# Two transformer blocks on one window-attention tile: QKV bias as a weight row, rotation from PSUM, full-height relative-position products, reordered loads and table work

## The edit

Four things are changed.

1. The bias of queries and keys becomes a 65th row of the second QKV weight, against a row of ones in the activations; the bias loads and adds go. DVE does both halves of the sine and the cosine of the rotation straight from PSUM, and POOL does none. In block 1 the high and low parts are also read from PSUM.
2. The relative-position products contract over 128 rows, of which 64 are zero. Both V products of block 1 are put behind relative blocks 1 and 3, and two dummy matmuls behind each of blocks 0, 2, 4 and 5. V has another bank.
3. Loads: the constants go on ACT's queue, ahead of the first QKV weight; SP waits for x to land before it issues the rest; POOL clears two tiles first and issues its three loads later.
4. `padding_table_low` on DVE moves from ahead of the first `normalise` of block 0 to behind `split_tokens` of block 0, and POOL's `split_tables` goes ahead of the split of block 1's first perceptron weight. Dummies: 14 for 10 at the start, 2 for 0 ahead of block 0's QKV.

```diff
--- before
+++ after
@@ -52,8 +52,8 @@
-WARM = {"load": (10, 0), "qkv": (0, 1), "stack": (8, 0), "second": (0, 0), "scores": (0, 6), 
-        "rel": (0, 0), "first": (0, 0), "maxima": (2, 1), "rows": (1, 1), "next_maxima": (0, 0), "first_exp": (0, 0),
+WARM = {"load": (14, 0), "qkv": (2, 1), "stack": (8, 0), "second": (0, 0), "scores": (0, 6), 
+        "rel": (0, 2), "first": (0, 0), "maxima": (2, 1), "rows": (1, 1), "next_maxima": (0, 0), "first_exp": (0, 0),
         "next_rows": (1, 1), "last_maxima": (0, 1), "values": (0, 1), "last_rows": (0, 0), "next_scores": (1, 0),
@@ -99,8 +99,7 @@
         pad_limit, pad_score, key_scale = (consts[:, AT["pad"].start + k:AT["pad"].start + k + 1] for k in range(3))
-        WQ0, WQ1 = each("WQ0", [P, 3 * C]), each("WQ1", [C1, 3 * C])
-        b_qkv = each("b_qkv", [P, 3 * C])
+        WQ0, WQ1 = each("WQ0", [P, 3 * C]), each("WQ1", [C1 + 1, 3 * C])
         WP = each("WP", [P, 2, C])
@@ -112,7 +111,7 @@
         RWf = sb("RWf", [ST, 2 * WS, RB])
-        RW = sb("RW", [ST, 2 * WS, RB], F32R)
+        RW = sb("RW", [P, 2 * WS, RB], F32R)
         PADf = sb("PADf", [P, NH, PW])
@@ -190,7 +188,7 @@
-        XT_BANK, QK_BANK, V_BANK = ((0, 7), (3, 5)), (1, 2), 5
+        XT_BANK, QK_BANK, V_BANK = ((0, 7), (3, 5)), (1, 2), 7
         STACK_BANKS = ((4, 5, 6), (7, 0, 1))
@@ -239,6 +237,10 @@
+        def queries_keys(l, t, keys):
+
+            return heads((bank[QK_BANK[t]] if l else QKR[:, t, :])[:, C * keys:C * keys + C])
+
         def rel_parts(ap):
@@ -252,6 +254,7 @@
         N_REL = len(REL_BANKS)
+        VALUES_AFTER = (1, 3)
@@ -279,13 +282,12 @@
             load("x", X0[:], d["x"])
-            load("consts", consts[:], d["consts"])
+            sp.wait_ge(in_["x"], 16)
             load("ones", ONEf[:], d["one"])
...
                     load("wq1", WQ0[l][:], d["wqkv1"][0:P])
-                    load("wq1", WQ1[l][:], d["wqkv1"][P:C])
-                    load("bq1", b_qkv[l][:], d["bqkv1"].broadcast_to([P, 3 * C]))
+                    load("wq1", WQ1[l][:], d["wqkv1"][P:C + 1])
                     load("rw", RWf[:], d["rw"])
@@ -327,30 +329,25 @@
-            def queries_keys(l, t):
-                dve.wait_ge(qk_mm, 2 * l + t + 1)
-                if l == 0 and t == 0:
-                    dve.wait_ge(in_["bq0"], 16)
-                elif t == 0:
-                    dve.wait_ge(in_["bq1"], 16)
-                v.tensor_tensor(QK[l][:, t, :], bank[QK_BANK[t]][:, 0:2 * C], b_qkv[l][:, 0:2 * C], ALU.add)\
-                    .then_inc(qk_done, 1)
-
             def rotate(t):
-                dve.wait_ge(qk_done, t + 1)
-                v.tensor_tensor(heads(QKC[:, t, :]), heads(QK[0][:, t, :]),
-                                cos_t[:, t:t + 1, :].broadcast_to([P, 2 * NH, HD]), ALU.mult).then_inc(cos_done, 1)
-
-            def rotated(t):
+                n = HD // 2
+                dve.wait_ge(qk_mm, t + 1)
+                qk = heads(bank[QK_BANK[t]][:, 0:2 * C])
+                for k in range(2):
+                    v.tensor_tensor(heads(QKS[:, t, :])[:, :, n * k:n * k + n], qk[:, :, n - n * k:HD - n * k],
+                                    sin_t[:, t:t + 1, n * k:n * k + n].broadcast_to([P, 2 * NH, n]), ALU.mult)\
+                        .then_inc(sin_done, 1)
+                v.tensor_tensor(heads(QKC[:, t, :]), qk, cos_t[:, t:t + 1, :].broadcast_to([P, 2 * NH, HD]), ALU.mult)\
+                    .then_inc(cos_done, 1)
+                dve.wait_ge(sin_done, 2 * t + 2)
                 dve.wait_ge(cos_done, t + 1)
-                dve.wait_ge(sin_done, 2 * t + 2)
                 v.tensor_tensor(QKR[:, t, :], QKC[:, t, :], QKS[:, t, :], ALU.add).then_inc(rope_done, 1)
...
-                src = heads((QK[l] if l else QKR)[:, t, C * keys:C * keys + C])
-                dve.wait_ge(high[keys], 2 * l + t + 1)
+                src = queries_keys(l, t, keys)
+                dve.wait_ge(high[1 if l else keys], 2 * l + t + 1)
                 if keys:
@@ -488,21 +488,14 @@
                         .then_inc(sine_signed, 1)
+                    dve.wait_ge(sine_signed, 1)
                 for t in range(2):
...
                     affine(l, 2 * l, 1, t, C1).then_inc(xg_dve, 1)
-                queries_keys(l, 0)
                 if l == 0:
                     rotate(0)
-                    queries_keys(l, 1)
-                    rotated(0)
                     rotate(1)
-                else:
-                    low_part(l, 0, 0)
-                    queries_keys(l, 1)
-                if l == 0:
-                    low_part(l, 0, 0)
-                    rotated(1)
+                low_part(l, 0, 0)
                 low_part(l, 0, 1)
@@ -519,8 +512,6 @@
                         padding_exp_sums()
-                if l == 0:
-                    padding_table_low()
                 normalise(l, 0)
@@ -529,6 +520,8 @@
                 split_tokens(l)
+                if l == 0:
+                    padding_table_low()
                 result(l)
@@ -607,9 +600,9 @@
+            act.dma_start(consts[:], d["consts"]).then_inc(in_["consts"], 16)
             act.dma_start(WQ0[0][:], d["wqkv0"][0:P]).then_inc(in_["wq0"], 16)
-            act.dma_start(WQ1[0][:], d["wqkv0"][P:C]).then_inc(in_["wq0"], 16)
-            act.dma_start(b_qkv[0][:], d["bqkv0"].broadcast_to([P, 3 * C])).then_inc(in_["bq0"], 16)
+            act.dma_start(WQ1[0][:], d["wqkv0"][P:C + 1]).then_inc(in_["wq0"], 16)
             act.wait_ge(warm, 1)
@@ -626,10 +619,10 @@
                     relative_high()
+                values(l)
                 if l:
...
                     copy(PREL[:], bank[PREL_BANK][:, 0:NH * PW].rearrange("p (h j) -> p h j", h=NH)).then_inc(prel_put, 1)
-                values(l)
                 maxima_rows(l, 0)
@@ -667,16 +660,6 @@
-            def sine_half(t):
-
-                pool.wait_ge(qk_done, t + 1)
-                n = HD // 2
-                for k in range(2):
-                    g_.tensor_tensor(heads(QKS[:, t, :])[:, :, n * k:n * k + n],
-                                     heads(QK[0][:, t, :])[:, :, n - n * k:HD - n * k],
-                                     sin_t[:, t:t + 1, n * k:n * k + n].broadcast_to([P, 2 * NH, n]), ALU.mult)\
-                        .then_inc(sin_done, 1)
-
             def attention_bias(l):
@@ -725,7 +708,6 @@
-                pool.wait_ge(wf_split, LAYERS)
                 pool.wait_ge(in_["rw"], 16)
@@ -776,19 +758,21 @@
             pool.wait_ge(pads_set, 1)
+            g_.memset(QT[ST:P, PAIRS:NH, :].bitcast(F32), 0.0).then_inc(rows_cleared, 1)
+            pool.wait_ge(rows_cleared, 1)
+            g_.memset(RW[ST:P].bitcast(F32), 0.0).then_inc(rows_cleared, 1)
+            pool.wait_ge(rows_cleared, 2)
+            g_.dma_start(RW[0:ST], d["rw"]).then_inc(in_["rh"], 16)
+            g_.dma_start(WH[1][:], d["w11"]).then_inc(in_["wh1"], 16)
             g_.dma_start(KT[ST:P], d["hot"].unsqueeze(1).broadcast_to([P - ST, NH, NT])).then_inc(in_["hot"], 16)
-            g_.dma_start(RW[0:ST, 0:2 * WS], d["rw"]).then_inc(in_["rh"], 16)
-            g_.dma_start(WH[1][:], d["w11"]).then_inc(in_["wh1"], 16)
-            pool.wait_ge(sine_signed, 1)
-            sine_half(0)
-            sine_half(1)
+            pool.wait_ge(rope_done, 1)
             scale_projection()
...
             pool.wait_ge(down_scaled, 1)
+            split_tables()
             split_fc1(1)
-            split_tables()
             inverse_deviation(1)
@@ -815,20 +799,18 @@
                 mm(o, XG[2 * l][:, 0, tok], WQ0[l][:, cols], start=True, stop=False)
-                return mm(o, XG[2 * l][0:C1, 1, tok], WQ1[l][:, cols], start=False, stop=True)
+                return mm(o, XG[2 * l][0:C1 + 1, 1, tok], WQ1[l][:, cols], start=False, stop=True)
...
                 pe.wait_ge(in_[f"wq{l}"], 2 * 16)
+                pe.wait_ge(ones_row, 1)
                 for t in range(2):
...
             def project_v(l, t):
-                if l == 0:
-                    wait_put(pe, 0, 0, N_STACK)
-                else:
-                    pe.wait_ge(rel_low, REL_BANKS.index(V_BANK) + 1)
+                wait_put(pe, l, 1, 1)
                 linear(bank[V_BANK][:, C * t:C * t + C], l, t, slice(2 * C, 3 * C)).then_inc(v_mm, 1)
@@ -854,18 +836,19 @@
                 pe.wait_ge(rw_split, 1)
+                pe.wait_ge(rows_cleared, 2)
                 full = N_REL - 2
...
                     elif k in QK_BANK:
-                        pe.wait_ge(qk_done, 2 + QK_BANK.index(k) + 1)
+                        pe.wait_ge(low[1], 2 + QK_BANK.index(k) + 1)
                     at, n = rel_block(b)
...
                     o = bank[k][0:RB, 0:NH * n].rearrange("p (r j h) -> p r j h", j=width, h=NH)
-                    q = QT[0:ST, :, at:at + n].rearrange("p h (r j) -> p r j h", j=width)
+                    q = QT[:, :, at:at + n].rearrange("p h (r j) -> p r j h", j=width)
@@ -873,12 +856,16 @@
                     last.then_inc(rel_mm, 1)
```

(39 more changed lines are left out.)

## The computation

```python
# block 0
qkv = x.reshape(B, N, C) @ w_qkv.T + b_qkv
q, k, v = ...
q = apply_rot_embed_cat(q, rope)      # cat([x1*cos - x2*sin, x2*cos + x1*sin])
k = apply_rot_embed_cat(k, rope)
attn = softmax(einsum('bhqd,bhkd->bhqk', q * hd ** (-0.5), k))
out = einsum('bhqk,bhkd->bhqd', attn, v)
x = shortcut + gamma_1 * h
x = shortcut + gamma_2 * (gelu(h @ w_fc1.T + b_fc1) @ w_fc2.T + b_fc2)
# block 1
attn = einsum('bhnd,bhmd->bhnm', q * scale, k)
rel_h = einsum('bnhwc,hkc->bnhwk', rq, Rh)
rel_w = einsum('bnhwc,wkc->bnhwk', rq, Rw)
attn = softmax(attn + rel_h[..., :, None] + rel_w[..., None, :])
```

## The kernel as it stood

| what | before |
|---|---|
| time, median of 3 runs (lowest to highest) | 130.85 us (129.89 to 134.75) |
| profiled execution: its time / span of its slowest core | 130.86 us / 128.7 us (core 3) |
| spans of the 8 cores | 127.9, 127.4, 126.4, 128.7, 128.2, 124.4, 127.0, 123.0 us |
| mean granted PE clock of the cores (1 is 2.4 GHz) | 0.907, 0.879, 0.838, 0.907, 0.880, 0.877, 0.879, 0.875 |
| busy on core 3: PE, DVE, ACT, POOL | 112.1, 63.6, 49.1, 43.1 us |
| DMA | 8.59 MB, engines busy to about 37 us |
| block 0: second QKV bias add starts / second rotation ends | 15.21 us / 19.03 us |
| block 1: relative products / scores of heads begin | 77.87 us / 87.42 us |

### One profiled run, no edit

One profiled execution on the slowest core, in us unless ns is written; L12 is line 12 of the kernel. 1 busy time (PEld: TensorE's weight loads), 2 busy tenths in 40 slices (PEclk: granted clock), 3 DMA queues, 4 the chain that ended last, 5 costly groups with the idle time before them and its releaser, 6 DMA issues.

```text
span 128.7 us, 2035 instructions; the slowest of 8 cores (123.0 to 128.7 us)
## 1 busy us (share of the span) xinstructions
PE 112.1 (87%) x778; PEld 90.5 (70%) x778; DVE 63.6 (49%) x160; ACT 49.1 (38%) x103; POOL 43.1 (33%) x59
## 2 busy tenths in 40 slices
PE   6769999597996069978998999999999998997992
PEld 6633497475983029857995488988979975784991
DVE  5352399989600143473046489645387422557002
ACT  0070035424775005025362277530132866504530
POOL 8097499998039800060006000000022220123000
PEclk9999999999999955999999999755556999999999
DMA  3999999999610000000000000000000000000001
GB/s 96 222 104 132 265 317 274 278 262 291 257 78 0 0 8 0 0 0 0 5 0 0 3 0 0 5 0 0 0 0 5 3 0 0 0 5 0 0 0 61
DMA packets 3849, 8.59 MB, mean 67 GB/s; under 512 B 384, under 2 KB 2048, under 8 KB 3840
## 3 DMA queue, kind: packets, MB, share of 16 engines
q1 hardware_dynamic: 2464, 5.93, 17.6%
q0 software_dynamic: 1008, 1.80, 5.7%
q10 hardware_dynamic: 368, 0.74, 4.0%
HBM read 8.27 MB, written 0.20 MB: 66 GB/s over the span
## 4 chain that ended last, share of the span: by engine, by line
PE 51%; DMA 16%; SPq 11%; DVE 8%; POOL 6%; issue 4%; POOLq 0%; ACT 0%; DVEq 0%
DMA W<-in_w 16%; SPq L279 11%; PE bank L1031 6%; PE bank L1020 5%; PE bank L1038 5%; PE bank L916 4%; PE bank L873 3%; PE bank L871 3%; PE bank L818 3%; PE bank L946 3%; PE bank L1004 2%; PE bank L817 2%; PE bank L947 2%; PE bank L846 2%; PE bank L965 2%
## 5 line engine op out<-in xcount | busy, mean ns | idle before, releaser
L1038 PE MATMUL bank<-ones 128*128 128x128 f32 x158 | 27.3, 321 | 1.0 <-DVE ones L475 1.0
L1038 PEld LDWEIGHTS bank<-ones 128*128 128x128 f32 x158 | 24.3, 230 | 3.6 <-issue 2.5
L405 DVE TENSOR_REDUCE smax<-bank 128x2 f32<-128x392 f32 (+1 forms) x24 | 13.9, 620 | 3.8 <-PE bank L916 3.6
L600 ACT ACTIVATE PT<-bank 128x452 f32<-128x452 f32 x24 | 12.6, 548 | 6.5 <-PE bank L947 6.0
L668 POOL TENSOR_TENSOR rstd<-veps,half 128x1 f32<-128x1 f32 x8 | 4.3, 552 | 29.1 <-DVE veps L318 29.1
L947 PE MATMUL bank<-mT,ONE 128*128 128x196 f32 (+1 forms) x48 | 12.7, 285 | 0.0
L947 PEld LDWEIGHTS bank<-mT,ONE 128*128 128x128 f32 x48 | 9.6, 200 | 0.0
L545 ACT ACTIVATE XG<-bank,consts 128x128 f32<-128x128 f32 (+1 forms) x8 | 3.7, 456 | 15.1 <-PE bank L812 15.1
L1031 PE MATMUL bank<-W,GT 128*128 128x192 f32 x48 | 9.1, 325 | 0.0
L709 POOL TENSOR_TENSOR WL<-W,WH 128x768 fp32r<-128x768 f32 x4 | 7.2, 1820 | 5.6 <-DMA W<-in_w 5.5
L539 ACT ACTIVATE QT<-bank 64x512 fp32r<-64x512 f32 (+4 forms) x13 | 6.9, 555 | 5.6 <-PE bank L873 3.6
(11 more groups left out here) (123 smaller groups left out, 226.4 us busy)
## 6 DMA issues: line engine op xcount, KB each, us to landing
W<-in_w SPq DMA_DIRECT2D x2, 768.0 KB, 18.2
W<-in_w SPq DMA_DIRECT2D x2, 576.0 KB, 19.7
bias<-in_bias SPq DMA_DIRECT2D x2, 384.0 KB, 16.4
KT<-in_hot POOLq DMA_DIRECT2D x1, 768.0 KB, 21.1
WH<-in_w POOLq DMA_DIRECT2D x1, 768.0 KB, 23.8
WP<-in_wproj SPq DMA_DIRECT2D x2, 192.0 KB, 14.8
WQ<-in_wqkv ACTq DMA_DIRECT2D x1, 288.0 KB, 4.6
b_qkv<-in_bqkv ACTq DMA_DIRECT2D x1, 288.0 KB, 10.1
```

The lines of the kernel that those rows point to most:

```text
L405: v.tensor_reduce(smax[t][l][:, i // 2, ODD * (i % 2):ODD * (i % 2) + 2], bank[S_BANKS[u % 3]][:, 0:2 * keys].rearrange("p (h k) -> p h k" ...
L600: a.activation(PT[:, h, :], bank[ST_BANKS[h % len(ST_BANKS)]][:, 0:SROW], ACT.Exp).then_inc(p_exp, 1)
L1038: mm(bank[k][:, 0:P], ones[:], ones[:], start=True, stop=True)
```

## On the chip

The kernel now needs 8.8% less time.

The changed kernel takes 119.06 us (median of 4 runs, 118.82 to 120.36); the kernel before, run beside it, 131.43 us. The ratio is 0.912, 95% interval 0.905 to 0.919; it is taken over the fast runs alone, those in which no die lagged at a lower clock, and so is not quite the quotient of the two medians. The forecast was 120.3 us, 116 to 125.

The account below looks back on a forecast made before the run. The prediction took waits and block 1's half clock as the limits, PE's 87% busy being much dummies. Terms: 7.5 + 2 - 0.6 + 2.5 = 11.4 us, less 0.9 us for core 2, giving 120.3 us, range 116 to 125.

Parts of the forecast that it names:

- The table wait: Block 0 attention: without DVE's 10.22 us wait for block 1's padding table, about 7.5 us are won.
- core 2 waits less: Slowest-core allowance: core 2 (126.4 us, clock 0.838) seems to stall less and win less, so 0.9 us is taken back.
- The start: Block 0's rotation: sine, cosine and sum on DVE alone, from PSUM, take about 2 us, so 2 us are won.
- some more: Block 0's start: a further unsized gain if the extra dummies raise the clock ahead of QKV.
- Block 1's clock: Block 1 scores and padding products: full-height products and fillers keep the clock up, winning 4 to 5 us; 55%, so 2.5 us.
- the fillers: Block 1's relative stage: the eight added dummies cost 0.9 us.
- Block 1's missing bias add: Block 1: dropping the bias add gives 0.3 us.
- The strongest way to the other side: Perceptron weights come 5 us later, POOL holds the deviation, the clock falls elsewhere, the table's gain is lost: 132 us; slower 0.02.

## Review

### Why the prediction was right on the time, and where its terms were not

The main cause of the gain is a pair that works together. The table work for block 1, which on DVE stood ahead of block 0's first `normalise`, is moved behind it, and block 0's rotation ends 6.3 us sooner (12.8 us for 19.1 us in the mean of the cores); without the first, most of the second is waited away. With the table work put back alone the changed kernel took 128.66 us for 119.06 us. With the table work moved alone in the kernel before, it took 127.05 us for 131.45 us. So by these medians the table is worth 4.4 us by itself and 9.6 us with the rest in place, and the rest is worth 2.8 us by itself and 8.0 us with the table out of the way. The runs with the table work moved alone scatter (124.77 to 129.2 us), so marks of the traces are the better measure of how far the two help each other (the times at which DVE reaches fixed places, as a mean of the eight cores): the end moves by 5.2 us for the table alone and 9.4 us with the rest in place, by 2.2 us for the rest alone and 6.3 us with the table out of the way. The reason is in the traces: the table hung on POOL, and POOL's order hung on a weight that lands late. In the kernel before POOL stood idle 3.5 to 7.7 us ahead of its last weight split on five cores and at most 1.2 us on the other three; with the faster start and the table put back it stood idle there 4.2 to 7.1 us on all eight. What the start won could hardly bring the end of that wait forward: with the table put back the first `normalise` came only 2.5 us sooner in the mean of the cores than in the kernel before (40.7 us for 43.2 us), though the maxima had begun 6.8 us sooner.

**The table wait (forecast 7.5 us: a size off when taken alone).** The forecast read a wait of 10.22 us on DVE, counted only the 5.4 us between the last exponential and the weighted values, and added 2.1 us of the 2.5 us by which block 0's way from there to the second token transpose was longer than block 1's. The direction and the reason were right: the weighted values now follow the exponential at once, and that way is 8.3 us for 10.2 us. Alone the move measured 4.4 us (5.2 us in the marks), since the forecast was read from core 3, where the wait ended last (44.68 us; 39.8 to 44.5 us elsewhere). That core 2 waits less was right (1.50 us for 10.22 us), but it did not cap the gain: its granted clock had been 0.58 between 24 and 35 us in that execution, in the traced execution after the change it was 1.00 there, and this core was the fastest (112.2 us). That is chance in part: in two other runs of the changed kernel core 2 is the slowest (117.1 and 117.4 us).

**The start (forecast 2 us and "some more": the term that was mis-sized most).** The way to the first maxima of block 0 shrank from 19.4 to 13.6 us in the mean of the cores, and x came 0.9 us sooner, 6.7 us together. The forecast counted the rotation alone, and that well: sine, cosine and sum of a tile take 1.74 us on DVE (11.04 to 12.78 us, core 4) where 2 us were expected. Two more things were there to be read in the trace before:

- On five cores PE stood idle 1.46 to 3.76 us ahead of the token transposes and QKV ran at half clock; on a sixth it idled 1.17 us and the clock fell within QKV. On core 3 a pair (L817) took 1.62 us where block 1 took 0.81 to 0.91 us. The granted clock in the profile's rows says 1.00 there, so it had to be read from the durations.
- On the other two, cores 4 and 6, PE idled 0.42 and 0.49 us and QKV ran at full clock to 10.6 and 10.8 us, and yet the rotation ended at 17.9 and 19.5 us. There DVE waited 3.98 and 5.49 us for the bias load, and then DVE and POOL got in each other's way.

The timeline of the kernel before, core 4, shows the second of them:

```profile
11.56 0.56 DVE L336 TENSOR_TENSOR QK<-bank,b_qkv 128x384 f32<-128x384 f32 x1 [3.98 <-DMA b_qkv<-in_bqkv]
12.16 0.56 DVE L342 TENSOR_TENSOR PT<-QK,consts 128x384 f32<-128x384 f32 x1
12.63 0.55 DVE L336 TENSOR_TENSOR QK<-bank,b_qkv 128x384 f32<-128x384 f32 x1
...
14.59 0.93 DVE L342 TENSOR_TENSOR PT<-QK,consts 128x384 f32<-128x384 f32 x1
...
16.52 1.35 DVE L348 TENSOR_TENSOR PT<-PT 128x384 f32<-128x384 f32 x1
```

The same cosine took 0.56 and 0.93 us, and the sum that takes 0.56 us undisturbed took 1.35 us, while POOL worked from 12.3 us on. After the change the cosine reads PSUM and takes 0.55 us both times, and the sum 0.56 us. The Trainium skill, page "SBUF — State Buffer", section "SBUF: two separate sides", says that VectorE and GpSimd share one pair of SBUF ports as an exclusive lock, which a VectorE operation with both inputs in SBUF takes against a GpSimd operation that reads SBUF. The trace agrees: 1.35 us against 0.56 us for the sum of two SBUF tiles, and 0.55 us for the bias add with an input in PSUM (12.63 us) while POOL multiplied. In the changed kernel the collision is moved, not gone: when POOL takes up its next work at 13.02 us, an operation on two SBUF tiles of 192 columns takes 1.03 us where it took 0.35 us just before.

Of the start's parts the order of the loads is the one tried by itself: with constants and x loaded as before, the ratio was 0.947 instead of 0.912 (measured on another chip) and the marks end 2.8 us later, with the transposes and ACT waiting for the constants. With the dummies alone as before the kernel took 120.84 us for 119.06 us, through one core whose clock fell in QKV. The bias row and the rotation from PSUM were not undone alone; that they carry most of the rest is an inference from the timelines and not shown.

**Block 1's clock (forecast 2.5 us won, at 55%: missed).** The forecast took 87.5 to 95.7 us of the kernel before, with a wholly busy PE at half clock, as work that full-height products and fillers would bring to full clock and so to half the time. Both steps failed. The clock was held through the relative stage (1.00 in the mean for 0.70), but that stage did not get shorter: with two V products of 0.6 us and four fillers of about 0.45 us (two dummies each) in it, it grew from 8.4 to 9.9 us. Behind it the clock was at half again for most of the scores (0.56 for 0.50). And the busy PE had been filled with things that cost nothing there: the V products covered the waits for relative low parts and for the padding maxima. Moved forward they are paid in full, and the waits they covered lie bare, 1.20 us ahead of the scores and 1.24 us ahead of the transposes of the padding maxima on core 4. With block 1's products all put back the kernel took 116.98 us for 119.06 us. So this part of the change is a loss of 2.1 us, where the forecast had it at 2.5 us won less 0.9 us for the fillers. The fillers were mis-sized too. The trace has four matmuls of 0.11 us for two dummies, so the eight take 1.8 us and not 0.9 us: with the fillers alone left out (on another chip) the relative stage is 1.8 us shorter in the mean of the cores, and the way from its start to block 1's residual add 1.3 us. With all of block 1's products put back that way is 2.4 us shorter. So about half of the loss is the fillers. The rest comes with the V products and the zero rows, which were not tried apart; the durations speak for the V products, as 14 products of 36 columns take 0.70 us with the zero rows and without.

**The small terms.** Block 1's missing bias add was put at 0.3 us; the stage up to the first relative low part is 0.9 us shorter (12.8 us for 13.7 us). The strongest way to the other side, weights 5 us later that hold POOL, did not come: the last weight landed at about 32.5 us on the slowest core instead of 37.2 us. 8.00 MB were moved for 8.59 MB; what else brought it forward was not tried.

So the time was met by luck, because two errors cancelled: the start and the table together brought more than was forecast (11.2 us in the marks of the traces for 9.5 us), and block 1 lost 2.1 us instead of winning 1.6 us.

### What to carry to other kernels

Before pricing work ahead of an in-order wait, ask what the end of that wait hangs on: if it hangs on something fixed, such as the last weight to land, what is gained ahead of it hardly counts (2.2 us of it here, and 6.3 us once the wait was gone), and removing the wait is worth more with every other gain. The time of a PE that is wholly busy at half clock is not what a full clock would win: look which of its work merely covers a wait, since work that is moved away from there turns from free into paid. Read every core at the start, as two cores can reach the same late mark for different reasons.

### What the runs showed of the hardware that was not expected

- The granted clock in the rows was 1.00 on core 3 of the kernel before between 5 and 20 us, while its QKV pairs took 1.62 us, as at half clock, and the dummies 0.24 us for 0.11 us later on.
- In block 1 the granted clock fell to 0.50 while the rows showed PE wholly busy (64-row products with 32 output columns). With 128 rows and V products between, the granted clock of the stage was 1.00 with fillers and 0.96 without them, and it fell behind the stage. The Trainium skill, page "TensorE: Matmul & The Clock Gate", section "Part 1: The HAM clock gate", says that the default state is throttled and activity releases it. The idle times ahead of the transposes agree with that (1.46 us and more: half clock on five cores; 0.49 us and less: full clock on two), though in between they do not decide: with 1.21 us (changed kernel, core 6) the QKV products ran at full clock, with 1.17 us (kernel before, core 1) the clock fell within them. The fall in block 1 came with a busy share of 1.00, so that share alone does not tell whether the clock will be held.
- At half clock the small relative products do not take twice as long: with block 1's products put back, 14 products of 24 columns and 64 rows took 0.60 to 0.63 us on core 3, before its clock fell, and 0.90 to 0.91 us on core 4 at half. With 128 rows, 64 of them zero, and at full clock they took 0.60 to 0.68 us (core 4 of the changed kernel, with and without fillers), so the added rows cost next to nothing here.
